# TensorE's routed experts: 36 pairs written out in place of a loop of two, with the experts' names made once

## The chip, the cores and the metric

The kernel runs on one core of a Trainium2 chip. The metric is device time in microseconds (us). The kernel before took 348.24 us as the median of three runs (346.54 to 348.41).

## What is computed

A transformer layer on 4 x 1024 tokens of 128 channels: layer norm and causal attention with a residual, then layer norm and a mixture of experts with a residual.

```
x = x + attention(layernorm(x))
h = layernorm(x)
shared = sum over 2 shared experts of (silu(h @ w1.T) * (h @ w3.T)) @ w2.T
logits = h @ router.T + bias;  top 2 of 8 experts per token, softmax of the two logits as weights
out = x + shared + sum over the token's 2 experts of weight * (silu(h @ w1.T) * (h @ w3.T)) @ w2.T
```

The hidden width of an expert is 256.

## The kernel before

Each engine has its own instruction stream, written out by hand, and the streams meet through counting semaphores. Attention fills the first stretch. The router's choices are made beside it: GpSimd sends each normalised token row to a buffer in device memory (xbuf), sorted by expert and padded so that a slot of 128 rows belongs to one expert. There are 72 slots, handled as 36 **pairs** of slots. Before the routed pairs TensorE computes the shared experts for the first 4 of 8 groups of tokens (the last `down` ends that part); the other 4 groups follow the pairs.

For a pair p the work goes round five engines:

- SyncE loads two slots of 128 rows into `xg` (line 298, in `load_slots`). It may start on pair p only when the transposes of pair p - 2 have read the buffer (semaphore tx) and VectorE's `row_meta(p - 2)` has copied the rows' numbers and weights out of it (semaphore emeta, signalled by line 796). For each slot it reads the row's address from a table into a register first.
- TensorE `x_transpose` (two transposes, L1072) waits for the two loads. ScalarE copies the result (`gT_hi`, L528), VectorE makes the remainder (`gT_lo`, L801).
- TensorE `e_up` (six matmuls, lines 888 to 890 of `product`, three for each slot) multiplies by the weights of the slot's expert. The expert is known only at run time, so the weights' address is computed in registers of TensorE's sequencer.
- ScalarE's silu (L534) and VectorE's product (`e_mul`, L807), then TensorE `h_transpose` (four transposes, L1092), ScalarE's copy `ehT` (L540), and TensorE `e_down` (four matmuls per pair, L1104, which the profile records as eight), again with the expert's address from registers.
- VectorE `y_out` (L817, L818) weights the rows, GpSimd sends them to ybuf (L385).

TensorE's stream puts one pair's turn together as: x_transpose of the next pair, e_up of this one, h_transpose of the one before, e_down of the one before that. Two such turns are one step of a hardware loop of 16 steps (`pe.Fori`, L1124). At its head a step loads one word from a table (`step_wi`, L1109), into which the expert numbers of eight slots are packed, three bits each. Each use of an expert shifts and masks that word again (`expert`). The first three turns and the last ones stand outside the loop. In what follows a pair is even or odd by its number p. The even pairs' transposes stand at the head of a loop step.

Before each use of a register-addressed operand stands `alone(pe)` (L226), an instruction that only increments a semaphore and carries the waits. ScalarE, VectorE, GpSimd and SyncE have loops of two pairs of their own, and the change does not touch them.

Of the kernel before, what the change touches and what calls it, by code (L numbers as in the profile page):

```python
# [14 lines left out]
P = 128  # L15
# [5 lines left out]
def done(n):  # L21

    return n + 1 + CREDIT
# [20 lines left out]
def build(nc, x, small, wall, out, xbuf, ybuf, HID, E):  # L44
# [11 lines left out]
    PAIRS = SLOTS // 2  # L56
# [14 lines left out]
    with ExitStack() as ctx:  # L71
        def sb(name, shape, dt=F32):
            return ctx.enter_context(nc.sbuf_tensor(name, shape, dt))

        def sem(name):
            return ctx.enter_context(nc.semaphore(name))
# [73 lines left out]
        step_wi = sb("step_wi", [1, PAIRS // 2], I32)  # L150
# [8 lines left out]
        ehT = [sb(f"ehT{n}", [P, 512]) for n in range(2)]  # L159
# [9 lines left out]
        def bank(n, cols=512, first=0):  # L169
            return ps[:, n * 512 + first:n * 512 + first + cols]  # L170
# [54 lines left out]
        def alone(eng):  # L225
            eng.sem_inc(S["passed"], 1)  # L226
# [9 lines left out]
        s_xg = [sem(f"s_xg{n}") for n in range(4)]  # L236
# [327 lines left out]
        def _(ve):  # L564
# [174 lines left out]
            def step_table():  # L739
# [4 lines left out]
                by_step = slot_w[:].rearrange("o (i s) -> o i s", s=4)  # L744
                L = PAIRS // 2
                own.link(ve.scalar_tensor_tensor(out=step_w[:], in0=by_step[:, 0:L, 1], scalar=8.0, in1=by_step[:, 0:L, 0],
                                                 op0=ALU.mult, op1=ALU.add))
                for s in range(2, 7):
                    own.link(ve.scalar_tensor_tensor(out=step_w[:], in0=by_step[:, s // 4:s // 4 + L, s % 4], scalar=float(8 ** s),
                                                     in1=step_w[:], op0=ALU.mult, op1=ALU.add))  # L750
                ve.scalar_tensor_tensor(out=step_wi[:], in0=by_step[:, 1:1 + L, 3], scalar=float(8 ** 7), in1=step_w[:],
                                        op0=ALU.mult, op1=ALU.add).then_inc(S["tab"], 1)
# [50 lines left out]
            def e_mul(i, off):  # L803
                p, par = 2 * i + off, off % 2
                ve.wait_ge(S["esilu"], done(p))
                ve.wait_ge(S["eth"], done(p - 2))
                ve.tensor_tensor(slots(ehid[par][:]), slots(esil[par][:]), halves(pair_banks(par), 1),  # L807
                                 ALU.mult).then_inc(S["emul"], 1)

            def y_out(i, off):  # L810
                p, par = 2 * i + off, off % 2
                s = bass.ds(2 * p, 2)
                ve.wait_ge(S["emeta"], done(p))
                ve.wait_ge(S["ysent"], done(p - 2))
                ve.wait_ge(S["ey"], done(p))
                alone(ve)
                ve.tensor_copy(yid[par][:], ids[:, s]).then_inc(S["yid"], 1)  # L817
                ve.tensor_tensor(yrow[par][:], bank(6 + par, 2 * C).rearrange("p (k c) -> p k c", c=C),  # L818
                                 wts[:, s].unsqueeze(2).broadcast_to([P, 2, C]), ALU.mult).then_inc(S["eyout"], 1)
# [13 lines left out]
            with ve.Fori(1, PAIRS // 2 - 1) as i:  # L833
# [7 lines left out]
                y_out(i, 0)  # L841
            L = PAIRS // 2 - 1
            e_mul(L, 1)
            y_out(L, -1)
# [38 lines left out]
        def _(pe):  # L883
            credit(pe, "tx", "eh", "eth", "ey")

            def product(dst, a_hi, a_lo, b_hi, b_lo):

                pe.matmul(dst, a_lo, b_hi, start=True, stop=False)  # L888
                pe.matmul(dst, a_hi, b_lo, start=False, stop=False)  # L889
                return pe.matmul(dst, a_hi, b_hi, start=False, stop=True)  # L890
# [104 lines left out]
            for n in range(NA):  # L995
                b, k = n // TB, n % TB
# [62 lines left out]
                up(g, 3)  # L1059
            down(NB - 1)  # L1060

            def expert(word, off, k):

                return bass.ds(pe.snap((word >> (3 * (2 + 2 * off + k))) & 7), 1)

            def x_transpose(i, off):
                p, par = 2 * i + off, off % 2
                for k in range(2):
                    pe.wait_ge(s_xg[2 * par + k], (i + off // 2 + 1) * 16)
                pe.wait_ge(S["xlo"], done(p - 1))  # L1070
                for k in range(2):
                    last = pe.transpose(bank(0, P, k * P), xg[:, 2 * par + k, 0:C], ident[:])  # L1072
                last.then_inc(S["tx"], 1)

            def e_up(i, off, word):
                p, par = 2 * i + off, off % 2
                pe.wait_ge(S["xlo"], done(p))
                pe.wait_ge(S["emul"], done(p - 2))
                alone(pe)
                for k in range(2):  # L1080
                    ex, c = expert(word, off, k), slice(k * P, (k + 1) * P)
                    w = [w_parts[:, NSH:NX, :, s, :][:, ex, :, :].rearrange("p o m c -> p (o m) c") for s in range(2)]
                    dst = bank(2 + 2 * par + k).rearrange("p (m c) -> p m c", c=P)
                    last = product(dst, gT_hi[par][:, c], gT_lo[par][:, c], w[0], w[1])
                last.then_inc(S["eh"], 1)

            def h_transpose(i, off):
                p, par = 2 * i + off, off % 2
                pe.wait_ge(S["emul"], done(p))
                pe.wait_ge(S["ehT"], done(p - 1))  # L1090
                for j in range(4):
                    last = pe.transpose(bank(1, P, j * P), ehid[par][:, j * P:(j + 1) * P], ident[:])  # L1092
                last.then_inc(S["eth"], 1)

            def e_down(i, off, word):
                p, par = 2 * i + off, off % 2
                pe.wait_ge(S["ehT"], done(p))
                pe.wait_ge(S["eyout"], done(p - 2))
                alone(pe)
                for k in range(2):  # L1100
                    e = expert(word, off, k)
                    for j in range(2):
                        w = w_dn[:, NSH:NX, j * C:(j + 1) * C]
                        last = pe.matmul(bank(6 + par, C, k * C), ehT[par][:, (2 * k + j) * P:(2 * k + j + 1) * P],  # L1104
                                         w[:, e, :].rearrange("p o c -> p (o c)"), start=j == 0, stop=j == 1)
                last.then_inc(S["ey"], 1)

            def step_word(i):
                return pe.value_load(step_wi[0:1, bass.ds(i, 1)])  # L1109

            pe.wait_ge(S["tab"], 1)
            after(pe, "addb", NB - 1)
            x_transpose(0, 0)
            x_transpose(0, 1)
            word = step_word(0)
            e_up(0, 0, word)
            x_transpose(0, 2)
            e_up(0, 1, word)
            h_transpose(0, 0)
            x_transpose(0, 3)  # L1120
            e_up(0, 2, word)
            h_transpose(0, 1)
            e_down(0, 0, word)
            with pe.Fori(1, PAIRS // 2 - 1) as i:  # L1124
                word = step_word(i)
                x_transpose(i, 2)
                e_up(i, 1, word)
                h_transpose(i, 0)
                e_down(i, -1, word)
                x_transpose(i, 3)  # L1130
                e_up(i, 2, word)
                h_transpose(i, 1)
                e_down(i, 0, word)
            L = PAIRS // 2 - 1
            word = step_word(L)
            e_up(L, 1, word)
            h_transpose(L, 0)
            e_down(L, -1, word)
            pe.wait_ge(S["emul"], done(2 * L))
            up(NB, 0)  # L1140
            h_transpose(L, 1)
            e_down(L, 0, word)
            pe.wait_ge(S["ehT"], done(2 * L + 1))
            up(NB, 1)
            e_down(L, 1, word)
            pe.wait_ge(S["emul"], done(2 * L + 1))
            up(NB, 2)
            up(NB, 3)
            pe.wait_ge(S["eyout"], done(2 * L + 1))
            for g in range(NB + 1, NG):  # L1150
                up(g, 0)
                up(g, 1)
# [35 lines left out]
```

## Time and profile before

| | before |
|---|---|
| median of three runs | 348.24 us |
| the profiled execution's own time | 346.43 us |
| its span | 344.7 us |
| PE (TensorE matmul) busy | 313.0 us, 91% of the span |
| DVE (VectorE) busy | 205.4 us, 60% |
| ACT (ScalarE) busy | 158.0 us, 46% |
| POOL (GpSimd) busy | 153.0 us, 44% |
| granted TensorE clock, mean | 0.995 |

### The profile page before, as it was taken

What the parts mean: (1) busy time and instruction counts of PE and PEld (TensorE: products, weight loads), DVE (VectorE), ACT (ScalarE), POOL (GpSimd) and SP (SyncE); (2) the same over time, 40 slices, a digit from 0 to 9 for tenths busy, and PEclk for the clock granted to TensorE, in tenths of its full rate; (3) what the DMA queues carried; (4) which work ended last, traced back from release to release, by engine and by line L of the source; (5) the groups of instructions that cost most, each with busy time, mean ns of one, the idle gap of its engine ahead of it and who ended that gap; (6) DMA issues with size and microseconds to landing.
All of it is one profiled execution on the core that took longest, in us unless ns stands there. A gap on an engine that the chain in (4) does not pass through costs nothing.

```text
span 344.7 us, 7889 instructions
## 1 busy us (share of the span) xinstructions
PE 313.0 (91%) x2018; PEld 256.5 (74%) x2019; DVE 205.4 (60%) x745; ACT 158.0 (46%) x321; POOL 153.0 (44%) x179
## 2 busy tenths in 40 slices
PE   1989889999999989698896999999999999999994
PEld 1667767787787768577675888888888888888884
DVE  5457687667566684548642555555555555456556
ACT  1685777377553644523221544444443544452220
POOL 6100217375555757667000156656656666660000
PEclk9999999999999999899999999999999999999999
DMA  7912231011101101113100132232223232107934
GB/s 206 307 32 61 69 110 54 18 46 34 46 26 39 41 31 48 33 53 108 35 0 17 46 95 78 77 84 84 83 73 89 77 84 73 46 11 209 299 104 122
DMA packets 36773, 27.14 MB, mean 79 GB/s; under 512 B 4354, under 2 KB 33412, under 8 KB 36752
## 3 DMA queue, kind: packets, MB, share of 16 engines
q1 hardware_dynamic: 32400, 18.40, 19.9%
q0 software_dynamic: 4352, 8.47, 7.4%
q8 instruction: 12, 0.20, 0.3%
q14 instruction: 9, 0.07, 0.1%
HBM read 15.23 MB, written 12.14 MB: 79 GB/s over the span
## 4 chain that ended last, share of the span: by engine, by line
PE 76%; DVE 15%; issue 3%; ACT 3%; POOL 1%; DMA 1%; DVEq 0%
PE ps L888 10%; PE ps L1104 9%; PE ps L890 8%; PE ps L889 8%; PE ps L952 7%; PE ps L1029 7%; PE ps L925 5%; PE ps L1092 5%; PE ps L939 4%; PE ps L1072 3%; PE ps L907 2%; PE ps L971 2%; ACT prob L429 2%; DVE nmax L585 2%; PE ps L911 1%
## 5 line engine op out<-in xcount | busy, mean ns | idle before, releaser
L385 POOL DMA_INDIRECT ybuf<-yrow,yid x72 | 70.9, 985 | 75.5 <-DVE yrow L818 61.9
L364 POOL DMA_INDIRECT xbuf<-xrow,pos x64 | 63.1, 986 | 21.2 <-issue 18.0
L807 DVE TENSOR_TENSOR ehid<-esil,ps 128x512 f32<-128x512 f32 x36 | 24.8, 688 | 38.4 <-ACT esil L534 38.4
L534 ACT ACTIVATE esil<-ps 128x512 f32<-128x512 f32 x36 | 21.5, 597 | 44.9 <-PE ps L890 44.9
L501 ACT ACTIVATE sil<-ps 128x512 f32<-128x512 f32 x32 | 19.0, 597 | 48.4 <-PE ps L890 48.4
L952 PE MATMUL ps<-v_sb,pT 128*128 128x129 f32 x288 | 38.6, 279 | 0.0
L1104 PE MATMUL ps<-w_dn,ehT 128*128 x288 | 38.1, 275 | 0.0
L429 ACT ACTIVATE prob<-ps,nmax 128x128 f32<-128x128 f32 (+7 forms) x32 | 23.7, 740 | 29.1 <-DVE nmax L585 29.0
L925 PE MATMUL ps<-xT,yT 128*128 128x512 f32 (+3 forms) x96 | 36.2, 487 | 0.0
L952 PEld LDWEIGHTS ps<-v_sb,pT 128*128 128x128 f32 x288 | 34.8, 192 | 0.5 <-ACT pT L438 0.2
L1104 PEld LDWEIGHTS ps<-w_dn,ehT 128*128 128x128 f32 x288 | 35.1, 192 | 0.1
L371 POOL TENSOR_TENSOR rstd<-veps,mhalf 128x4 f32<-128x4 f32 (+1 forms) x8 | 11.2, 1394 | 53.6 <-DVE veps L612 53.6
L888 PE MATMUL ps<-w_parts,gT_lo 128*128 x72 | 31.7, 441 | 3.3 <-issue 1.7
L888 PE MATMUL ps<-x2h,w_parts 128*128 128x512 f32 x64 | 27.6, 431 | 6.7 <-DVE prob L714 5.3
L890 PE MATMUL ps<-w_parts,gT_hi 128*128 x72 | 28.6, 397 | 0.0
L889 PE MATMUL ps<-w_parts,gT_hi 128*128 x72 | 28.3, 393 | 0.0
L585 DVE TENSOR_REDUCE nmax<-ps 128x1 f32<-128x128 f32 (+7 forms) x32 | 23.8, 748 | 4.8 <-PE ps L926 4.8
L890 PE MATMUL ps<-x2h,w_parts 128*128 128x512 f32 x64 | 25.9, 404 | 0.0
L889 PE MATMUL ps<-x2l,w_parts 128*128 128x512 f32 x64 | 25.8, 403 | 0.0
L594 DVE RECIPROCAL rinv<-ps 128x1 f32<-128x1 f32 x32 | 5.6, 176 | 32.4 <-PE ps L952 32.3
L939 PE MATMUL ps<-ident,prob 128*128 128x128 f32 x144 | 21.5, 276 | 3.3 <-ACT prob L429 2.4
L528 ACT ACTIVATE gT_hi<-ps 128x256 fp32r<-128x256 f32 x36 | 13.8, 384 | 22.6 <-PE ps L1072 22.5
(135 smaller groups left out, 600.1 us busy)
## 6 DMA issues: line engine op xcount, KB each, us to landing
xg<-xbuf SPq DMA_DIRECT2D x72, 65.0 KB, 1.8
raw<-wall SPq DMA_DIRECT2D x10, 256.0 KB, 2.7
xrow<-ybuf SPq DMA_DIRECT2D x8, 256.0 KB, 5.2
out<-x_all SPq DMA_DIRECT2D x8, 256.0 KB, 2.3
x_all<-x SPq DMA_DIRECT2D x3, 512.0 KB, 6.9
w_dn<-wall SPq DMA_DIRECT2D x1, 1280.0 KB, 8.4
ybuf<-yrow,yid POOLq DMA_INDIRECT x72, 2.3
xbuf<-padrow SPq DMA_DIRECT2D x16, 65.0 KB, 2.8
```

What stands on the lines that cost most here:

```text
L364: pl.indirect_dma_start(out=xbuf, out_offset=bass.IndirectOffsetOnAxis(ap=pos[:, g, n:n + 1], axis=0), in_=xrow[k][b % 2][:, tile, :], in_ ...
L385: pl.indirect_dma_start(out=ybuf, out_offset=bass.IndirectOffsetOnAxis(ap=yid[par][:, k:k + 1], axis=0), in_=yrow[par][:, k, :], in_offset ...
L429: act.activation(prob[k % 2][:, 0:(i + 1) * P], bank(2 * (k % 2), (i + 1) * P), ACT.Exp, bias=nmax[:, n:n + 1]).then_inc(S["prob"], 1)
L585: ve.tensor_reduce(nmax[:, n:n + 1], bank(2 * (k % 2), (i + 1) * P), AXX, ALU.max, negate=True).then_inc(S["nmax"], 1)
L807: ve.tensor_tensor(slots(ehid[par][:]), slots(esil[par][:]), halves(pair_banks(par), 1), ALU.mult).then_inc(S["emul"], 1)
L888: pe.matmul(dst, a_lo, b_hi, start=True, stop=False)
L889: pe.matmul(dst, a_hi, b_lo, start=False, stop=False)
L890: return pe.matmul(dst, a_hi, b_hi, start=False, stop=True)
L925: pe.matmul(bank(base, c1 - c0, c0), yT[b % 2][:, q], xT[b % 2][:, c0:c1], start=True, stop=c1 < width)
L939: last = pe.transpose(bank(chunk_bank(c), P, (j - j0) * P), prob[k % 2][:, j * P:(j + 1) * P], ident[:])
L952: last = pe.matmul(bank(6, C + 1), pT[n % 2][:, j * P:(j + 1) * P], v_sb[b % 2][:, j, 0:C + 1], start=j == 0, stop=j == i)
L1104: last = pe.matmul(bank(6 + par, C, k * C), ehT[par][:, (2 * k + j) * P:(2 * k + j + 1) * P], w[:, e, :].rearrange("p o c -> p (o c)"), st ...
```

## The change

TensorE's routed part is written out for all 36 pairs, so that there is no loop counter, no branch and no semaphore target computed in a register. `experts(p)` loads the word for every even pair at a fixed address and makes the two names of a pair as values that both e_up and e_down use. It is called after the next pair's transposes and before e_up. The order of matmuls is the same, and so are the waits. The diff, cut to its core:

```diff
             down(NB - 1)
 
-            def expert(word, off, k):
-
-                return bass.ds(pe.snap((word >> (3 * (2 + 2 * off + k))) & 7), 1)
-
-            def x_transpose(i, off):
-                p, par = 2 * i + off, off % 2
+            names, word = {}, {}
+
+            def experts(p):
+
+                if p < PAIRS:
+                    i, off = p // 2, p % 2
+                    if off == 0:
+                        word[i] = pe.value_load(step_wi[0:1, i:i + 1])
+                    names[p] = [bass.ds(pe.snap((word[i] >> (3 * (2 + 2 * off + k))) & 7), 1) for k in range(2)]
+
+            def x_transpose(p):
+                if p >= PAIRS:
+                    return
+                par = p % 2
                 for k in range(2):
-                    pe.wait_ge(s_xg[2 * par + k], (i + off // 2 + 1) * 16)
+                    pe.wait_ge(s_xg[2 * par + k], (p // 2 + 1) * 16)
...
-            def e_up(i, off, word):
-                p, par = 2 * i + off, off % 2
+            def e_up(p):
+                par = p % 2
...
                 for k in range(2):
-                    ex, c = expert(word, off, k), slice(k * P, (k + 1) * P)
+                    ex, c = names[p][k], slice(k * P, (k + 1) * P)
...
-            def e_down(i, off, word):
-                p, par = 2 * i + off, off % 2
+            def e_down(p):
+                if p < 0:
+                    return
+                par = p % 2
...
                 for k in range(2):
-                    e = expert(word, off, k)
                     for j in range(2):
...
-                                         w[:, e, :].rearrange("p o c -> p (o c)"), start=j == 0, stop=j == 1)
+                                         w[:, names[p][k], :].rearrange("p o c -> p (o c)"), start=j == 0, stop=j == 1)
...
-            def step_word(i):
-                return pe.value_load(step_wi[0:1, bass.ds(i, 1)])
 
             pe.wait_ge(S["tab"], 1)
             after(pe, "addb", NB - 1)
-            x_transpose(0, 0)
-            x_transpose(0, 1)
-            word = step_word(0)
-            e_up(0, 0, word)
...
-            with pe.Fori(1, PAIRS // 2 - 1) as i:
-                word = step_word(i)
-                x_transpose(i, 2)
-                e_up(i, 1, word)
-                h_transpose(i, 0)
-                e_down(i, -1, word)
-                x_transpose(i, 3)
-                e_up(i, 2, word)
-                h_transpose(i, 1)
-                e_down(i, 0, word)
...
+            x_transpose(0)
+            experts(0)
+            for p in range(PAIRS):
+                x_transpose(p + 1)
+                experts(p + 1)
+                e_up(p)
+                h_transpose(p - 1)
+                e_down(p - 2)
```

The first of two places in TensorE's stream is the head of a loop step of the kernel before, from the loop's register set-up to the first matmul of e_up. L1109 is the word, L1069 and L1070 are the waits for `xg`, L888 REGISTER_ALU the shift and mask of the expert's number, the ISA rows compute an address.

```order
L1124 ISA
L1109 TENSOR_LOAD step_wi
L1069 ISA
L1070 ISA [waits s_xg1,s_xg0]
L1072 MATMUL ps<-ident,xg 128x128 [waits s_xlo]
L1072 MATMUL ps<-ident,xg 128x128
L1078 REGISTER_ALU [waits s_xlo]
L888 REGISTER_ALU [waits s_emul]
L888 REGISTER_ALU
L888 ISA
L888 MATMUL ps<-w_parts,gT_lo 128x512
```

The same place in the changed kernel, the turn that transposes an even pair:

```order
L1080 MATMUL ps<-ident,xg 128x128 [waits s_xlo,s_xg1,s_xg0]
L1080 MATMUL ps<-ident,xg 128x128
L1069 TENSOR_LOAD step_wi
L888 REGISTER_ALU [waits s_xlo,s_emul]
L888 REGISTER_ALU
L888 ISA
L888 MATMUL ps<-w_parts,gT_lo 128x512
```

The word's load has moved from ahead of the waits for `xg` to behind them. The shift and mask of e_up still stand at e_up, at the first use of the name, and not where `experts` is called. Four register instructions of the loop are gone here.

The second place is e_down, before (first half of a loop step):

```order
L1098 REGISTER_ALU [waits s_ehT]
L1104 REGISTER_ALU [waits s_eyout]
L1104 ISA
L1104 MATMUL ps<-w_dn,ehT 128x128
L1104 ISA
L1104 MATMUL ps<-w_dn,ehT 128x128
L1104 REGISTER_ALU x2
L1104 ISA
L1104 MATMUL ps<-w_dn,ehT 128x128
L1104 ISA
```

and in the changed kernel:

```order
L1115 ISA [waits s_ehT,s_eyout]
L1115 MATMUL ps<-w_dn,ehT 128x128
L1115 ISA
L1115 MATMUL ps<-w_dn,ehT 128x128
L1115 ISA
L1115 MATMUL ps<-w_dn,ehT 128x128
L1115 ISA
L1115 MATMUL ps<-w_dn,ehT 128x128
```

Here the shifts and masks are gone, and what is left for each matmul is the computation of its address.

## Rows read from the trace of the kernel before

**Rows 1.** The page, busy time by engine; then its chain by engine.

```profile
PE 313.0 (91%) x2018; PEld 256.5 (74%) x2019; DVE 205.4 (60%) x745; ACT 158.0 (46%) x321; POOL 153.0 (44%) x179
...
PE 76%; DVE 15%; issue 3%; ACT 3%; POOL 1%; DMA 1%; DVEq 0%
```

**Rows 2.** Timeline of PE, one loop step: start us, us, engine, line, operation.

```profile
232.33 1.06 PE L1104 MATMUL ps<-w_dn,ehT 128*128 x8
233.22 0.41 PE L1072 MATMUL ps<-ident,xg 128*128 128x128 f32 x2
233.78 0.49 PE L888 MATMUL ps<-w_parts,gT_lo 128*128 x1
...
236.60 0.38 PE L1072 MATMUL ps<-ident,xg 128*128 128x128 f32 x2
236.74 0.48 PE L888 MATMUL ps<-w_parts,gT_lo 128*128 x1
...
239.55 0.43 PE L1072 MATMUL ps<-ident,xg 128*128 128x128 f32 x2
```

**Rows 3.** Sequencer instructions by line: xcount, ns min/median/max, first and last start.

```profile
L1069 PEldq EVENT_SEMAPHORE  x2: 51/51/51, 233.0 to 235.8; - x2
...
L1090 PEldq EVENT_SEMAPHORE  x30: 51/51/51, 202.7 to 294.1; - x30
...
L1124 PEldq COMPARE_BRANCH  x16: 83/220/247, 200.2 to 295.5; - x16
...
L1109 PEldq TENSOR_LOAD <-step_wi x18: 297/303/497, 186.5 to 295.6; - x18
...
L888 PEldq ALU_OP  x2: 36/36/36, 233.5 to 233.6; - x2
```

**Rows 4.** The same wait's instruction in the window 228.3 to 229.5, and PE's timeline there.

```profile
L1069 PEldq EVENT_SEMAPHORE  x1: 51/51/51, 229.4 to 229.4; - x1
...
229.38 1.06 PE L1104 MATMUL ps<-w_dn,ehT 128*128 x8
```

**Rows 5.** Timeline of PE: e_up of pair 3, of pair 5 and of pair 33.

```profile
195.43 0.48 PE L888 MATMUL ps<-w_parts,gT_lo 128*128 x1
...
201.97 0.50 PE L888 MATMUL ps<-w_parts,gT_lo 128*128 x1 [0.25 <-issue]
...
290.80 0.49 PE L888 MATMUL ps<-w_parts,gT_lo 128*128 x1
```

**Rows 6.** Timeline of DVE after the transposes of an even pair (239.55).

```profile
240.18 0.42 DVE L818 TENSOR_TENSOR yrow<-ps,wts 128x256 f32<-128x256 f32 x1
241.03 0.17 DVE L795 COPY ids<-xg 128x2 int32 x1 [0.42 <-issue]
241.14 0.17 DVE L796 TENSOR_SCALAR wts<-xg 128x2 f32 x1
```

**Rows 7.** SyncE's sequencer, lines 294 and 298, window 241.3 to 244.

```profile
L294 SPq EVENT_SEMAPHORE  x1: 17/17/17, 241.3 to 241.3; - x1
...
L298 SPq DMA_DIRECT2D xg<-xbuf x2: 333/335/337, 242.2 to 243.4; - x2
...
DMA to landing us min/median/max: 1.8/1.8/1.8
```

**Rows 8.** A wait for `xg` that did wait: SyncE's issue, the wait, and PEld's timeline behind it.

```profile
L298 SPq DMA_DIRECT2D xg<-xbuf x1: 333/333/333, 187.5 to 187.5; - x1
...
L1070 PEldq EVENT_SEMAPHORE  x1: 1193/1193/1193, 188.1 to 188.1; - x1
...
189.37 0.20 PEld L1072 LDWEIGHTS ps<-ident,xg 128*128 128x128 f32 x2 [0.65 <-issue]
189.86 0.19 PEld L888 LDWEIGHTS ps<-w_parts,gT_lo 128*128 128x128 f32 x1 [0.29 <-issue]
```

**Rows 9.** Instruction queue, whole run (page), then window 0 to 184; PE's waits for "issue".

```profile
q8 instruction: 12, 0.20, 0.3%
...
q8 instruction: 9, 0.15, 0.4%
...
PE ps L888 <- issue: 1.7, 6, 0.6
...
PE ps L1072 <- issue: 1.1, 2, 0.8
```

More of the change, by code:

```diff
@@ L1085, in e_up, with h_transpose @@
                 last.then_inc(S["eh"], 1)
-            def h_transpose(i, off):
-                p, par = 2 * i + off, off % 2
+            def h_transpose(p):
+                if p < 0:
+                    return
+                par = p % 2
                 pe.wait_ge(S["emul"], done(p))
@@ L1093, in h_transpose @@
                 last.then_inc(S["eth"], 1)
-            def e_down(i, off, word):
-                p, par = 2 * i + off, off % 2
+            def e_down(p):
+                if p < 0:
+                    return
+                par = p % 2
                 pe.wait_ge(S["ehT"], done(p))
@@ L1104, in e_down @@
                         last = pe.matmul(bank(6 + par, C, k * C), ehT[par][:, (2 * k + j) * P:(2 * k + j + 1) * P],
-                                         w[:, e, :].rearrange("p o c -> p (o c)"), start=j == 0, stop=j == 1)
+                                         w[:, names[p][k], :].rearrange("p o c -> p (o c)"), start=j == 0, stop=j == 1)
                 last.then_inc(S["ey"], 1)
-            def step_word(i):
-                return pe.value_load(step_wi[0:1, bass.ds(i, 1)])
             pe.wait_ge(S["tab"], 1)
             after(pe, "addb", NB - 1)
-            x_transpose(0, 0)
-            x_transpose(0, 1)
-            word = step_word(0)
-            e_up(0, 0, word)
[L1117 to L1123, printed above, removed]
-            with pe.Fori(1, PAIRS // 2 - 1) as i:
-                word = step_word(i)
-                x_transpose(i, 2)
-                e_up(i, 1, word)
-                h_transpose(i, 0)
-                e_down(i, -1, word)
-                x_transpose(i, 3)
-                e_up(i, 2, word)
-                h_transpose(i, 1)
-                e_down(i, 0, word)
[L1134 to L1139, printed above, removed]
+            x_transpose(0)
[6 more added lines that the diff above has]
+                e_down(p - 2)
+            L = PAIRS - 1
+            pe.wait_ge(S["emul"], done(L - 1))
             up(NB, 0)
-            h_transpose(L, 1)
-            e_down(L, 0, word)
-            pe.wait_ge(S["ehT"], done(2 * L + 1))
+            h_transpose(L)
+            e_down(L - 1)
+            pe.wait_ge(S["ehT"], done(L))
             up(NB, 1)
-            e_down(L, 1, word)
-            pe.wait_ge(S["emul"], done(2 * L + 1))
+            e_down(L)
+            pe.wait_ge(S["emul"], done(L))
             up(NB, 2)
             up(NB, 3)
-            pe.wait_ge(S["eyout"], done(2 * L + 1))
+            pe.wait_ge(S["eyout"], done(L))
             for g in range(NB + 1, NG):
```

## The prediction

> **What bounds the kernel now.** I read the page first. TensorE's array is busy for 91% of the span and holds 76% of the chain that ended last; no other engine comes near [rows 1]. So the time moves only by what the array does not do, or waits for. In the routed part it does nothing that the change takes away, and the order of the matmuls stays. What is left to gain are its gaps, and the chain's own share of "issue" is small, so they had to be looked for in the timeline.
>
> The timeline of one loop step [rows 2] shows them. A turn that transposes an odd pair goes from 236.60 to 239.55, 2.95 us, with the first matmul of e_up 0.14 us behind the transposes. The turn at the head of the step goes from 233.22 to 236.60, 3.38 us, with e_up 0.56 us behind. The matmuls are the same. So a step takes 6.33 us where the array needs 5.90, and the 0.43 us are lost between the transposes and e_up. What stands there are instructions of the sequencer: the shift and mask at 233.5 and 233.6 [rows 3], after the loop's head.
>
> Why is the sequencer late? Its wait for the odd pair's rows ran at 229.4, when the array had just begun the e_down in front of those transposes [rows 4], so some 0.9 us ahead (e_down to transposes is 232.33 to 233.22 [rows 2]). The next two such waits ran at 233.0 and 235.8 [rows 3]: 3.6 us for the half with branch and word, 2.8 for the other, 6.4 together at the one decimal of these rows, so as long as the step. In it the sequencer never stood at a semaphore: its separate waits took 51 ns each, minimum and maximum alike, in 30 turns [rows 3]. It is working all the time. **The loop is bound by TensorE's sequencer**, and the array's own 5.90 us are hidden under it.
>
> **The change part by part.** (a) Gone from a step: the branch, 220 ns, the loop's set-up, the counting and the semaphore targets made in registers (nine instructions) and the seven shifts and masks of e_down. Two neighbouring shifts start 0.1 us apart though each takes 36 ns [rows 3], so I cost a register instruction at 0.1 us. Sixteen of them and the branch make 1.8 us; a few carried waits that now need an instruction of their own. The sequencer's work falls from 6.33 to some 4.5 to 5 us a step, under the array's 5.90. Taken alone, this makes the array the bound, 0.43 us less a step.
>
> (b) The word stays, 303 ns [rows 3], 18 times. It has moved behind the waits for the even pair's rows, ahead of e_up's shift and mask. With a lead of more than 0.4 us it is hidden; without it, it lies bare.
>
> (c) What is late next: the rows of the even pair. Follow them round. The transposes of pair 18 start at 239.55. VectorE first finishes y_out, turns its own loop, and then copies the rows' numbers; line 796 ends at 241.14 + 0.17 = 241.31, 1.76 us after the transposes [rows 6]. SyncE's wait passes at 241.3, its second slot is issued at 243.4 (2.1 us of address reading and issue) [rows 7]. The loads of this window landed 1.8 us after their issue [rows 7], so at 245.2. What the sequencer feels is a little more: where it did wait, the issue was at 187.5 and the wait ended at 188.1 + 1.19 = 189.3 [rows 8], 1.85 us. So the sequencer can pass the wait for pair 20 no earlier than 5.7 us after the transposes of pair 18. Behind that wait the first weights of e_up were loaded 0.52 us later (189.34 to 189.86 [rows 8]). In the changed kernel the word comes between, 0.30 and 0.06 to get to the next instruction: 0.88 us. So e_up behind the even transposes can't start before 5.72 + 0.88 = **6.60 us after the last even transposes**. In the loop of before this wait was already over when the slow sequencer came to it, so it shows nowhere.
>
> Let s be the distance from the even transposes to e_up: at least 0.13 (0.56 less the 0.43), in the loop before 0.56. The next even transposes come 5.77 us after e_up (233.78 to 239.55). The limit makes the next distance 6.60 - 5.77 - s = 0.83 - s. Two steps together therefore take 2 x 5.77 + 0.83 = 12.37 us, whatever the first s is (as it is at least 0.13, they alternate between long and short). That is **6.19 us a step**, against 6.35 (14 steps from pair 5 to pair 33, 201.97 to 290.80 [rows 5]).
>
> (d) The ends. The transposes of pairs 2 and 3 wait for rows that don't come earlier. The word before e_up of pair 1 costs 0.36 there, of which the wait for pair 3 swallows all but nothing; e_up of pair 3 comes some 0.15 us late, by the same 0.88 behind the rows of pair 4. From pair 3 to pair 5 it was 6.54 us before [rows 5], and is 5.9 now. After the last even transposes nothing differs that the array shows.
>
> The sum: first step, -0.65 + 0.15 = -0.5 us. Fourteen steps of -0.16, -2.2 us. VectorE enters its own loop late once, which puts the rows of pair 8 back, +0.2 us. Together **-2.5 us**: 346.43 becomes 343.9 for the profiled execution. Its time stands 1.8 under the median of the runs. The four times known are two at 346.5 and two at 348.3, so I forecast the changed kernel in their middle, 347.4 - 2.5 = **344.9 us**. About 0.5%, 1.7 us, is what a measurement of this kernel can tell from no change.
>
> What hides the rest: ScalarE and VectorE wait on TensorE in every turn (they are at 46% and 60% [rows 1]). SyncE needs 2.1 us for two slots and some 0.4 around them, so about 5.3 us for two pairs with its branch, under 6.19. Should a landing slip by 0.1 us, a step grows by 0.05, 0.7 us in all. Unknown is only how soon the sequencer sees the landing: 1.7 to 2.2 us after issue would bound it, -3.6 to 0 us in all.
>
> For the word's load the Trainium skill (Runtime: NRT & Kernel Launch, the preamble/postamble breakdown) gives another price: about 1.3 us for a TENSOR_LOAD, a register load from device memory. Here the same instruction reads a tile on the chip and takes 303 ns in this trace, so the trace disagrees. By 1.3 us the limit would be 7.6 and a step 6.69, and the change would cost some 5 us; I go by the row.
>
> **Rivals.** *A, the array is the bound.* If emeta, SyncE's issue or the landing come some 0.7 us sooner against the array than I add up, nothing is left of the limit, and the gain is the full 0.43 to 0.65 a step: 95.37 us between pairs 3 and 33 [rows 5] become 15 x 5.90 = 88.5, -6.9 us, 340.5 in the middle of the four times. For it: each link was measured in a loop where nothing pressed. Against it: each is a run of instructions whose lengths hardly vary. 20%.
>
> *B, nothing to measure.* The rows come later still, by 0.2 us or more a link (GpSimd's sends and the loads share the queues, and the landings reach 2.2 us), or the sequencer is no faster than before for a reason that I don't see: the names are not made a pair ahead, since shift and mask stand at e_up all the same. Between -1.5 and +1.5, 347.4. 20%.
>
> *C, slower: the code's supply.* The routed part's instructions are fetched once now, not held in a loop. Before, 12 blocks of code fed TensorE's 2018 matmuls, of which the loop repeated 480 [rows 1, 9]; 1538 in 12 blocks are 128 a block, so 480 more matmuls need 4 blocks and, with their register instructions, 6. The 9 blocks up to 184 us kept one of 16 engines busy for 0.4% x 16 x 184 = 11.8 us, 1.3 us each [rows 9]. If the sequencer stood for each, 6 x 1.3 = 7.8, and the sum is +5.3 us, 352.7. It decides from two stalled blocks on (2.6 against 2.5). Against it: the straight part before took such blocks, and all of PE's waits for "issue" are 1.7 + 1.1 us in the whole run, inside the routed part [rows 9]. The same page of the Trainium skill (Instruction fetch mechanics) calls the crossing of a block mostly hidden; by that rule C is worth nothing, and the trace agrees as far as the straight part goes. 10%.
>
> **The numbers.** My own case has 50%, A 20%, B 20%, C 10%. Faster by over 0.5%: four fifths of my case and A, 60%. Within: the rest of my case and most of B, 29%. Slower: C and a little of B, 11%. The range takes in A and B and leaves C out: 340.0 to 348.6 us.
>
> **What would show it.** In the changed trace: turns of 2.95 us behind odd transposes; even ones of 2.95 and 3.55 by turns, or all near 3.25; the sequencer's wait for xg at the even transposes longer than 51 ns, ended by SyncE's load; the word right behind it, between the transposes and e_up. SyncE's and VectorE's links as long as before. All turns at 2.95 would be A. A wait of 51 ns with e_up still 0.5 us behind would show the sequencer to be the bound still. Gaps of about a microsecond some six times in the routed part, beside packets on q8, would be C.

## The result and the profile after

| | before | changed kernel |
|---|---|---|
| median of 20 runs each, same chip | 347.01 us (345.98 to 348.51) | 349.4 us (347.17 to 351.42) |
| the profiled execution's own time | 346.43 us | 347.17 us |
| its span | 344.7 us | 345.4 us |

The ratio is 1.006, with a 95% interval of 1.0042 to 1.0077. The changed kernel is slower by 0.6%, where a gain of 2.5 us (0.7%) was forecast. Its profiled execution is the fastest of its 20, so the trace below shows the change at its best.

The page of the changed kernel, busy time by engine, the queue of code, and the chain by engine, answers to [rows 1] and [rows 9]:

```profile
span 345.4 us, 7608 instructions
PE 311.9 (90%) x2018; PEld 255.9 (74%) x2018; DVE 205.3 (59%) x745; ACT 158.2 (46%) x321; POOL 153.1 (44%) x179
q8 instruction: 18, 0.29, 0.4%
PE 73%; DVE 15%; issue 4%; ACT 3%; DMA 2%; POOL 1%; SPq 0%; DVEq 0%
```

TensorE's array does the same work. What differs is the code, 18 blocks of TensorE's in place of 12, and the chain: transfers (DMA) hold 2% of it in place of 1%, "issue" 4% in place of 3%.

PE's timeline in the changed kernel, e_up of pair 3, then six turns, then e_up of pair 33 (start, us, engine, line, operation), answers to [rows 2, 5]:

```profile
195.91 0.49 PE L888 MATMUL ps<-w_parts,gT_lo 128*128 x1
...
214.45 0.38 PE L1080 MATMUL ps<-ident,xg 128*128 128x128 f32 x2
214.59 0.48 PE L888 MATMUL ps<-w_parts,gT_lo 128*128 x1
...
217.39 0.38 PE L1080 MATMUL ps<-ident,xg 128*128 128x128 f32 x2
...
220.33 0.38 PE L1080 MATMUL ps<-ident,xg 128*128 128x128 f32 x2
221.20 0.49 PE L888 MATMUL ps<-w_parts,gT_lo 128*128 x1 [0.49 <-issue]
...
224.02 0.38 PE L1080 MATMUL ps<-ident,xg 128*128 128x128 f32 x2
...
226.96 0.38 PE L1080 MATMUL ps<-ident,xg 128*128 128x128 f32 x2
227.09 0.48 PE L888 MATMUL ps<-w_parts,gT_lo 128*128 x1
...
291.14 0.50 PE L888 MATMUL ps<-w_parts,gT_lo 128*128 x1
```

Odd turns take 2.94 us (217.39 to 220.33). The even ones take by turns 2.94 (214.45 to 217.39) and 3.69 (220.33 to 224.02). Two steps, 214.45 to 226.96, take 12.51 us, 6.25 each. That is the pattern forecast, at 6.25 for 6.19.

The sequencer's wait for xg in the routed part, then in the turn of 220.33 (window 217.5 to 220.5), and the word's load. The columns are those of [rows 3]:

```profile
L1078 PEldq EVENT_SEMAPHORE  x29: 51/197/2127, 200.2 to 289.3; - x29
...
L1078 PEldq EVENT_SEMAPHORE  x1: 1344/1344/1344, 218.9 to 218.9; - x1
...
L1069 PEldq TENSOR_LOAD <-step_wi x14: 296/300/307, 200.8 to 284.2; - x14
```

In the kernel before no such wait in the loop took more than 51 ns [rows 3]. Now the sequencer is early and stands for 1344 ns, until the rows of pair 12 have landed, at 220.2. The word comes behind that, as the order had shown.

And yet e_up of pair 3 to e_up of pair 33 takes 95.2 us (195.91 to 291.14), against 95.4 before [rows 5]. What the fast turns gain is lost in a few others. The worst two, in the same trace: PE's timeline around pair 21, the queues from 247.4 to 247.7, the sequencer's wait for xg in the turns of pairs 21 and 16, and SyncE's first load of pair 16 (issued at 229.6) from issue to landing:

```profile
246.06 0.38 PE L1080 MATMUL ps<-ident,xg 128*128 128x128 f32 x2
247.01 0.49 PE L888 MATMUL ps<-w_parts,gT_lo 128*128 x1 [0.57 <-issue]
...
250.25 0.41 PE L1080 MATMUL ps<-ident,xg 128*128 128x128 f32 x2 [0.26 <-issue]
...
253.56 0.38 PE L1080 MATMUL ps<-ident,xg 128*128 128x128 f32 x2
...
q8 instruction: 1, 0.02, 30.9%
...
L1078 PEldq EVENT_SEMAPHORE  x1: 1711/1711/1711, 248.5 to 248.5; - x1
...
L1078 PEldq EVENT_SEMAPHORE  x1: 2127/2127/2127, 231.4 to 231.4; - x1
...
DMA to landing us min/median/max: 3.4/3.4/3.4
```

The transposes of pair 21 came 4.19 us after those of pair 20. SyncE issued their second slot at 246.5, and the wait for it ended at 250.2 (248.5 + 1.71), 3.7 us later, where pair 12 took 1.9. While it was on the way, one packet of 16,384 bytes of code occupied one of the core's 16 DMA engines for 1.49 us. The trace shows what that did. A load raises its semaphore 16 times (288 events for 18 loads of pair 16's first slot's buffer); for this one the trace has 15 of these events (one record is missing), 14 by 248.33, 1.8 us after issue, and the last at 250.16. Pair 16 is the same: a block at 230.4, 15 events of its first slot by 231.46 and the sixteenth at 233.05, 15 of its second (issued at 230.8) by 232.78 and the last at 233.47, where the wait ended. A single part of each load was late, beside a block that held a single engine.

What did the two late loads cost? The turn to pair 16 took 3.66 us for 2.94, so 0.72. The turn to pair 21 is one of the long ones of the pattern, whose e_up waits for word and rows in any case (3.69 at pair 12), so the late load cost 0.50 there, and 0.37 in the next turn (3.31, 250.25 to 253.56). Together that is 1.6 us. The queues over the whole routed stretch, 200.5 to 310, in the changed kernel:

```profile
q8 instruction: 8, 0.13, 0.5%
q14 instruction: 1, 0.01, 0.0%
```

and in the kernel before, which has no packet on q8 there. Its last block ahead of this stretch came at 200.4, with the start of the loop, and no other while the loop ran:

```profile
q0 software_dynamic: 2208, 4.07, 10.9%
q14 instruction: 1, 0.01, 0.0%
```

### The profile page after: what moved, and what is told of

It reads as the page before. It is cut to its first block, busy times and chain, and to the rows that moved or that the text cites. A ratio compares the mean times of both kernels' runs of the same rounds, so it can differ in the third digit from the quotient of the medians.

```text
span 345.4 us, 7608 instructions
## 1 busy us (share of the span) xinstructions
PE 311.9 (90%) x2018; PEld 255.9 (74%) x2018; DVE 205.3 (59%) x745; ACT 158.2 (46%) x321; POOL 153.1 (44%) x179
## 4 chain that ended last, share of the span: by engine, by line
PE 73%; DVE 15%; issue 4%; ACT 3%; DMA 2%; POOL 1%; SPq 0%; DVEq 0%
PE ps L888 9%; PE ps L1115 9%; PE ps L890 8%; PE ps L889 8%; PE ps L952 7%; PE ps L1029 7%; PE ps L925 5%; PE ps L1102 4%; PE ps L939 4%; PE ps L907 2%; PE ps L1080 2%; PE ps L971 2%; ACT prob L429 2%; DVE nmax L585 2%; PE ps L911 1%
## 5 line engine op out<-in xcount | busy, mean ns | idle before, releaser
L888 PE MATMUL ps<-w_parts,gT_lo 128*128 x72 | 31.6, 439 | 3.6 <-issue 3.0
L888 PE MATMUL ps<-x2h,w_parts 128*128 128x512 f32 x64 | 27.7, 432 | 6.9 <-DVE prob L714 5.3
```

## The experiments

All ratios are to the kernel before, run beside it on the same chip. "Distance" is from e_up of pair 3 to e_up of pair 33 in the profiled execution: 95.4 us before, 95.2 changed.

| kernel | median us (lowest to highest, runs) | ratio, 95% interval | distance us |
|---|---|---|---|
| rows_early | 343.71 (342.96 to 344.83, 6) | 0.9916 (0.9887 to 0.9944) | 91.9 |
| addr_first | 341.78 (341.44 to 343.52, 6) | 0.9871 (0.9840 to 0.9902) | 90.6 |
| word_first | 347.85 (345.97 to 351.27, 12) | 1.0008 (0.9983 to 1.0034) | 95.9 |
| loop_feed_early | 345.9 (345.19 to 347.52, 12) | 0.9976 (0.9954 to 0.9999) | 95.3 |
| all_early | 340.2 (339.7 to 342.32, 6) | 0.9809 (0.9775 to 0.9842) | 89.5 |
| names_each_use | 349.19 (345.84 to 353.04, 12) | 1.0033 (1.0000 to 1.0067) | 97.1 |
| loop4 | 345.83 (344.48 to 347.91, 12) | 0.9955 (0.9931 to 0.9978) | 92.7 |
| loop4_feed_early | 340.94 (339.87 to 342.64, 6) | 0.9825 (0.9791 to 0.9859) | 88.6 |
| loop4_filled | 344.84 (344.03 to 346.22, 10) | 0.9949 (0.9922 to 0.9977) | 92.6 |
| loop4_filled_out | 345.73 (344.86 to 347.16, 10) | 0.9969 (0.9941 to 0.9997) | 94.1 |

### Give the rows slack, one link at a time

**addr_first**: the changed kernel, with SyncE's two address reads ahead of its waits.

```diff
+                rows = [sp.value_load(slot_ri[0:1, bass.ds(2 * p + k, 1)], ...) for k in range(2)]
                 sp.wait_ge(S["tx"], done(p - 2))
                 sp.wait_ge(S["emeta"], done(p - 2))
                 for k in range(2):
-                    r = sp.value_load(slot_ri[0:1, bass.ds(2 * p + k, 1)], ...)
                     q = 2 * par + k
-                    sp.dma_start(xg[:, q, :], xbuf[bass.ds(r, P), :]).then_inc(s_xg[q], 16)
+                    sp.dma_start(xg[:, q, :], xbuf[bass.ds(rows[k], P), :]).then_inc(s_xg[q], 16)
```

> The changed kernel, with SyncE's reading of the two row addresses ahead of its waits, so that the second load is issued some 0.7 to 1.0 us after the release in place of 2.06. Theory 1: the limit falls from 6.6 to about 5.5, as much as with the rows early; ratio about 0.985, the same turns. Theory 2: 0.995 or more. Theory 3: 1.006.

PE's timeline, e_up of pairs 3 and 33:

```profile
193.59 0.48 PE L889 MATMUL ps<-w_parts,gT_lo 128*128 x1
...
284.23 0.48 PE L889 MATMUL ps<-w_parts,gT_lo 128*128 x1
```

The distance falls to 90.6 us, and the time to 1.3% under the kernel before. The link that the prediction had put at 2.1 us of SyncE's work was indeed on the path, and most turns now take the 2.94 to 2.95 us that the array needs (15 steps of 5.89 are 88.4).

**rows_early**: the changed kernel, with VectorE's copy of the rows' numbers and weights for the next pair ahead of y_out. Its loop is rotated by that, and its last step peeled.

```diff
-            with ve.Fori(1, PAIRS // 2 - 1) as i:
-                row_meta(i, 2)
+            with ve.Fori(1, PAIRS // 2 - 2) as i:
                 x_rest(i, 2)
                 e_mul(i, 1)
+                row_meta(i, 3)
                 y_out(i, -1)
-                row_meta(i, 3)
                 x_rest(i, 3)
                 e_mul(i, 2)
+                row_meta(i, 4)
                 y_out(i, 0)
...
```

> The changed kernel, with VectorE's row_meta of the next pair ahead of y_out, so that SyncE is released about 1.0 us sooner after the even transposes. Theory 1 (the rows of the even pair come last: a limit of 6.6 us from even transposes to e_up, and blocks of code on the same DMA engines that now and then put a load 0.9 to 1.4 us back): the limit falls to about 5.7, under the array's 5.9 + 0.1; turns of 2.95 us throughout, but for up to five turns with a block of code beside the load, which lose 0 to 1 us each. About 341.5 us where the kernel before has 346.5, ratio 0.985. Theory 2 (the written-out code costs by itself: the sequencer stands at each block): the turns still lose a microsecond at each block, wherever the rows are, ratio 0.995 or more. Theory 3 (the sequencer is still the bound): no change from 1.006.

The direction is right, the size about half of what was expected (0.9916 for 0.985). Its trace has late rows again. The landings of xg from 197 to 295 us (in these views the profile knows the landing of a quarter to a half of the loads):

```profile
DMA to landing us min/median/max: 1.7/1.9/3.8
```

Three of its turns take 3.46, 3.75 and 3.78 us (pairs 16, 17 and 35).

**word_first**: the changed kernel, with the names of a pair made ahead of its transposes, so that the word's load stands before the wait for the rows.

```diff
-                x_transpose(p + 1)
                 experts(p + 1)
+                x_transpose(p + 1)
```

> The changed kernel, with the word's load ahead of the next pair's transposes and their waits. Theory 1: the limit falls by the word's 0.36, from 6.6 to 6.24, so that s and the next s together are 0.5 in place of 0.96: two steps take 0.46 us less, 3.2 us over 14 steps, ratio about 0.997; blocks of code still cost what they cost. Theory 2 and 3: within 0.5 us of the changed kernel, 1.006.

Where no load is late, the distance s from even transposes to e_up alternates between 0.14 us and 0.36 to 0.57. Over two turns of this kind that is 0.50 to 0.71, in the mean 0.61, where the changed kernel has 0.83 to 1.09, in the mean 0.95. So step (b) of the prediction was right: the word lay bare on the path. The time hardly shows it. The landings of xg, same window as above:

```profile
DMA to landing us min/median/max: 1.7/1.9/3.8
```

The turns to pairs 7, 8, 16, 21 and 34 take 3.69, 3.65, 4.04, 3.62 and 4.43 us in place of 2.94 to 3.3. With 0.61 in two turns a step should take (2 x 5.77 + 0.61) / 2 = 6.08 us and the distance 5.9 + 14 x 6.08 = 91.0; it is 95.9. The late turns cost some 5 us, which ate the gain.

### The same feed for the loop of before

**loop_feed_early**: the kernel before with the edits of rows_early and addr_first.

> The kernel before, loop and all, with both changes to the feed of rows (row_meta ahead of y_out, addresses ahead of the waits). Theory 1, with the loop bound by TensorE's sequencer: nothing changes, steps of 6.33 us, ratio 0.998 to 1.002. If rows were what bound the kernel before too, it would gain up to 0.43 us a step, 6 us, 0.983.

PE's timeline of one loop step (L1082 is the transposes):

```profile
232.01 0.41 PE L1082 MATMUL ps<-ident,xg 128*128 128x128 f32 x2
232.56 0.49 PE L898 MATMUL ps<-w_parts,gT_lo 128*128 x1
...
235.38 0.38 PE L1082 MATMUL ps<-ident,xg 128*128 128x128 f32 x2
...
238.33 0.43 PE L1082 MATMUL ps<-ident,xg 128*128 128x128 f32 x2
```

The step is 6.32 us (232.01 to 238.33) as before, 3.37 for the turn with the branch and 2.95 for the other, and e_up still stands 0.55 us behind the transposes. Earlier rows do nothing here, since the sequencer bounds this loop. The same two edits are worth 0.2% here, and 1.3% of the time where the sequencer has less to do (loop4 below, 0.9955 to 0.9825).

**all_early**: the changed kernel with rows_early, addr_first and word_first together.

> The changed kernel with all three: row_meta ahead of y_out, addresses ahead of SyncE's waits, the word ahead of the transposes. Theory 1: the rows are ready 2 us before they are asked for, so that even a load that a block of code puts back by 1.5 us is hidden: turns of 2.95 us throughout, 95.4 us from e_up of pair 3 to that of pair 33 become 88.5, ratio 0.980 to 0.983. Theory 2 (the sequencer itself stands at a block of code): some turns still longer by 0.3 to 1 us at a block although the rows are there; ratio 0.985 or more.

The ratio is 0.9809, the distance 89.5 us. From pair 5 on every turn but three takes 2.94 to 2.96 us, what the array needs, although the blocks of code are still fetched. Slack in the feed swallows them, with the exception of two places near 203 and 218 us. VectorE's waits from 200 to 225 in this kernel (line waited for, us in total, times, longest):

```profile
DVE yid L818 <- POOLq L393: 5.1, 6, 1.5
```

There it waited for GpSimd's sends of earlier results to have landed. The turns to pairs 7, 8 and 13 (3.19, 3.39 and 3.39 us) lost 1.1 us together.

### Fewer sequencer instructions without new code

**loop4**: the kernel before with a loop of eight steps of four turns, in which the names made for e_up are kept for e_down, in three pairs of four. For that e_up makes the names of both its slots ahead of its first matmul.

```diff
-            with pe.Fori(1, PAIRS // 2 - 1) as i:
-                word = step_word(i)
...
+            with pe.Fori(0, PAIRS // 4 - 1) as j:
+                kept = {}
+                for h in range(2):
+                    i = 2 * j + 1 + h
+                    word = step_word(i)
+                    x_transpose(i, 2)
+                    kept[2 * h + 1] = e_up(i, 1, word)
+                    h_transpose(i, 0)
+                    e_down(i, -1, word, kept.get(2 * h - 1))
+                    x_transpose(i, 3)
+                    kept[2 * h + 2] = e_up(i, 2, word)
+                    h_transpose(i, 1)
+                    e_down(i, 0, word, kept.get(2 * h))
...
```

> The kernel before, with a loop of 8 steps of four turns in place of 16 of two, the names of two pairs in four kept for e_down: half the branches and fewer shifts, but hardly more code, so no more blocks than before. The feed of rows is as in the kernel before. Theory 1: the sequencer's work falls to some 5.7 us for two turns, the rows of the even pair set 6.06 (the word is ahead of their wait), and no block stands in their way: 15 x 0.3 = 4.4 us less, ratio 0.986 to 0.990, against 1.001 for the written-out kernel with the word first, which has the same limit and seven blocks. Theory 2 without collisions (written-out code costs nothing by itself and the loss lay elsewhere): the same 1.001 as that kernel.

The page's queues for this kernel from 200.5 to 300 us, and its e_up of pairs 3 and 33:

```profile
q8 instruction: 1, 0.02, 0.1%
...
197.38 0.49 PE L888 MATMUL ps<-w_parts,gT_lo 128*128 x1
...
290.10 0.49 PE L888 MATMUL ps<-w_parts,gT_lo 128*128 x1
```

The gain is smaller than expected (0.9955 for 0.986 to 0.990). Its steps take about 6.19 us for the 6.06 expected, and no turn in the steady part is longer than 3.43 us. The rows of the even pairs are last here too: the last part of pair 14's second slot landed at 227.44, and the sequencer passed the wait for it at 227.47. Behind that wait the first product of e_up starts at 228.30, 0.83 us later (0.98 in the changed kernel), though the word is no longer there, since the register instructions of both names are. So the limit is 6.5 to 6.75 us, about that of the changed kernel. The distance of 92.7 us is also what the forecast of the change comes to (95.4 - 0.65 - 2.2 + 0.2), but by luck: the forecast had the word behind the wait, and this kernel has shifts and masks there. What it shows is the pace of such a limit with no code fetched in the loop; its one block came at 202.3.

**loop4_feed_early**: loop4 with rows_early and addr_first.

> The loop of four turns with both changes to the feed of rows. Theory 1: neither rows nor blocks are left, the array is the bound but for what the sequencer lacks: turns of 2.95 us, ratio 0.980 to 0.983, and a spread of times no wider than that of the kernel before. If the loop's sequencer work is more than 5.9 us for two turns, it stays at 0.985 or above with 51 ns waits.

0.9825 and 88.6 us of distance, the array's pace from end to end. Now nothing but the array bounds the routed part, with a loop still in place.

### A repeat of the changed kernel

**names_each_use** was meant to undo one half of the change: the code written out, but each name made anew wherever it is used.

```diff
-                    names[p] = [bass.ds(pe.snap((word[i] >> (3 * (2 + 2 * off + k))) & 7), 1) for k in range(2)]
...
+            def name(p, k):
+                return bass.ds(pe.snap((word[p // 2] >> (3 * (2 + 2 * (p % 2) + k))) & 7), 1)
...
-                    ex, c = names[p][k], slice(k * P, (k + 1) * P)
+                    ex, c = name(p, k), slice(k * P, (k + 1) * P)
```

> The changed kernel with the names made again at each use, in e_down too: eight register instructions more for two turns, 0.8 us of the sequencer's work, which is then about 5.5 us, under the array's 5.9. Theory 1: sharing the names bought nothing, the time is that of the changed kernel, 1.003 to 1.009. If the sequencer were still near the bound, it would be slower by up to 0.3 us a step, 1.015 or more.

It undid nothing. The compiler shared the equal expressions of this code without a loop, and the program has as many instructions as the changed kernel, 7608 executed in both, with as many shifts and masks. So the half "names made once" could not be taken away in this manner, and what it is worth alone wasn't measured. As a repeat the kernel is useful: equal instructions gave 349.19 us here and 349.4 there, runs from 345.84 to 353.04, and a profiled distance of 97.1 us where the first had 95.2. The landings of xg:

```profile
DMA to landing us min/median/max: 1.8/1.9/3.4
```

Eleven of its turns take 3.5 us or more, where the changed kernel's first trace has eight. What the blocks cost is a matter of which loads they happen to meet.

### Blocks of code alone

So far blocks came only together with TensorE's code written out. The last pair of kernels separates them. **loop4_filled** is loop4 with 12 instructions for each pair that only increment a semaphore, on ScalarE behind gT_hi and on GpSimd behind its sends.

```diff
                 act.activation(gT_hi[par][:], bank(0, 2 * P), ACT.Copy).then_inc(S["xhi"], 1)
+                for _ in range(12):
+                    alone(act)
...
                                           oob_is_err=False).then_inc(s_yw[2 * par + k], 16)
+                for _ in range(12):
+                    alone(pl)
```

> The loop of four turns (345.83 us), with 12 instructions that only increment a semaphore added to each pair on ScalarE (behind the copy gT_hi) and 12 on GpSimd (behind the two sends), all inside the loops that these engines have. TensorE's stream is that of the loop of four turns. It is the control of the next kernel. Twelve such instructions should take 0.6 to 1.2 us of a turn of 3.08 us on an engine busy for less than half of it. Both theories: no code packet of 16,384 bytes inside the routed stretch (at most one at its edge), no load of rows later than 2.2 us, first product of pair 3 to that of pair 33 in 92.7 to 94.5 us, time 345 to 349 us. If ScalarE's fillers reach silu or the copy ehT, the steps are longer than 6.17 us by the same amount each, and the next kernel is to be compared with this one alone.

**loop4_filled_out** has the same instructions, but the loops of these two engines are written out.

```diff
-            with pl.Fori(0, PAIRS // 2 - 1) as i:
+            for i in range(0, PAIRS // 2 - 1):
...
-            with act.Fori(0, PAIRS // 2 - 1) as i:
+            for i in range(0, PAIRS // 2 - 1):
```

> The same instructions as the control with its fillers, but ScalarE's and GpSimd's loops of two pairs written out, so that their code is fetched in about 4 to 6 packets of 16,384 bytes inside the routed stretch; TensorE's, VectorE's and SyncE's streams are unchanged, loops as before. Theory 1 (code packets share the DMA engines with the loads of rows, and a load they meet lands 1 to 2 us late, which a turn that waits for rows loses): loads later than 2.2 us reappear, each over a code packet, one to four of them, and the time between pair 3 and pair 33 is 1 to 4 us over the control's; median ratio to the control 1.003 to 1.012. Rival (the late loads come from TensorE's own stream being written out, or from chance, and code packets of other engines do nothing): no late load, 0 +- 0.4 us against the control, or slightly less, since two loops' register instructions are gone. If TensorE stands by itself behind a packet of another engine's code, without a late load, that would be a third way.

The control, queues of code from 200.5 to 300, and its waits of PE from 200 to 292 us:

```profile
q8 instruction: 1, 0.02, 0.1%
q14 instruction: 1, 0.01, 0.0%
...
PE ps L892 <- issue: 0.5, 3, 0.2
```

The kernel with the two loops written out, the same views, then PE's timeline at pair 7:

```profile
q14 instruction: 11, 0.09, 0.4%
q8 instruction: 1, 0.02, 0.1%
...
PE ps L1076 <- DMA xg<-xbuf: 0.3, 1, 0.3
PE ps L892 <- issue: 0.2, 1, 0.2
...
204.66 0.43 PE L1076 MATMUL ps<-ident,xg 128*128 128x128 f32 x2 [0.29 <-DMA xg<-xbuf]
```

The fillers themselves cost nothing (distance 92.6 for 92.7). Ten more packets of code come with the written-out loops, of 8,192 bytes and 0.3 to 0.8 us each, 5.3 us of one engine's time in all, where the changed kernel's seven between 200 and 291 us held one for 8.1. The packets are half as large as the expectation took them to be. Each has one block of TensorE's code, at the start of its loop. TensorE's, VectorE's and SyncE's instructions are the same in both kernels. The distance grows by 1.5 us. The medians differ by 0.9 us, as do the lowest runs (0.8) and the highest (0.9), though the two intervals overlap. Pair 7's second load was issued at 201.3, and its transposes were still waiting for it shortly before 204.66. Code packets ran at 202.2, 202.8 and 204.1. The control's load for that pair held nobody up. A second one is pair 22's: its second slot, issued at 249.1, was complete 2.4 us later, with a code packet at 250.0, the sequencer passed the wait at 251.55, as it landed, and the turn took 3.24 us. That is theory 1 in sign, at the lower end of its size (in the medians just under it): a kernel gets slower by packets of code alone, and two late loads stand beside them. It isn't all of it: GpSimd's sends landed up to 4.3 us after issue here and up to 3.4 in the control, and turns between 276 and 283 us lost 0.1 to 0.2 us each with no late load. Whether these engines stood at a block themselves stays open.

## Why the prediction was wrong

**(a) The loop is bound by TensorE's sequencer: right.** loop_feed_early gained 0.2% from two edits that are worth 1.3% in loop4, where the sequencer has less to do, and loop4 itself sped the loop up with fewer instructions on it and the same feed of rows. In the changed kernel the sequencer stands at the wait for xg.

**(b) The word lies bare behind the wait: right.** word_first took s over two turns from 0.95 to 0.61 in the mean, 0.34 for the 0.36 that the prediction had.

**(c) The rows of the even pair are late next: right, and nearly in size.** The limit was put at 6.60 us from one pair of even transposes to the e_up behind the next. It measures 6.75 (214.45 to 221.20) and 6.76 (220.33 to 227.09). The step is 6.25 us for 6.19. VectorE's link held, SyncE's held, and the 0.15 lie behind them. From 214.45 on, the second slot was issued 3.85 us after the transposes for the 3.87 taken, the wait ended 1.92 us after the issue for 1.85, and e_up came 0.98 us behind the wait for 0.88. In 14 steps 0.06 us each are 0.8 us. It is an upper end, since most long turns further on take 3.52 to 3.66 us for the 3.69 here.

**The step that failed is the landing taken as a constant.** The prediction had each load land 1.8 us after issue and bounded the doubt by 1.7 to 2.2 us, the rows of a kernel whose routed part fetches no code. In the changed kernel loads took up to 3.7 us (pair 21, issue to the end of the wait), in word_first and rows_early up to 3.8. Two late loads cost 1.6 us in the profiled run. With the 0.8 of (c) this is 2.4, where 2.5 is missing: the distance was forecast at 92.7 us and is 95.2. The remaining 0.7 us by which the span got longer lies ahead of pair 3 (0.5) and behind pair 33 (0.4), which the change hardly touches, less 0.1 in between. The median of the 20 runs is a further 2.2 us over the profiled one. That blocks meet more loads in a slower execution would explain it, and names_each_use, whose profiled distance is 1.9 us longer with as many instructions, fits that. But one of the 20 executions has a trace, so this part isn't shown.

The evidence that the blocks do it: in the late loads one part of 16 is late, while a code packet holds one engine. word_first and loop4 have the word ahead of the rows' wait and the same feed of rows, and word_first has the lower limit (mostly 6.24 to 6.47 us where no load is late), yet its distance is 3.2 us longer and its ratio 1.0008 for 0.9955, with intervals that don't meet; it has the blocks and the late turns. The changed kernel is 2.5 us over loop4, of which some 0.8 is pace (6.25 us a step for 6.19) and 1.6 the two late loads. In the six kernels with TensorE's code written out, 46 of the 408 loads from 184 us on had a code packet running beside their own, and 36 of these were complete more than 2.4 us after issue, of the other 362 seven (a late load has somewhat more time to meet a packet). loop4_filled_out gets slower by packets alone. And in all_early and addr_first, where the rows are early, the same blocks cost 1 to 2 us in the whole routed part. What was not tried is TensorE's own seven blocks added to a kernel whose TensorE loops, so their full price rests on these comparisons.

**Rival C had the sign and the wrong place.** It priced the blocks, six at 1.3 us, by a sequencer that stands at each, gave that 10%, and dismissed it because the straight part before showed no such stall. The six or seven blocks did come, at 1.0 to 1.5 us each. TensorE's sequencer isn't seen to stand at them: the turn around the block at 216.4 (214.45 to 217.39) took 2.94 us. On that the Trainium skill (Runtime: NRT & Kernel Launch, Instruction fetch mechanics), which calls the crossing of a block mostly hidden, agrees with the trace. The cost lies with another transfer. That term was missing: what a block does to a load that has just become the last thing TensorE waits for. The prediction made the rows critical in (c) and counted the blocks in C, and never put the two together.

**Rival A** (array bound, 340.5 us) is what all_early and loop4_feed_early are, at 340.2 and 340.94: the price of the full gain was right, and it took two or three more edits to have it. **Rival B's** reason, landings that vary, was nearest to the truth, but bounded by 2.2 us, and it looked to GpSimd's sends for the cause. Sends and loads do not share queues, as it said: the loads' 3.86 MB (58 of 65 KB) from 200.5 to 310 are all on q1, the sends are on q0.

The version to keep is all_early (340.2 us, 1.9% under the kernel before) or loop4_feed_early (340.94 us, 1.8%), whose runs overlap. Both beat the two kernels of this study.

## What to carry to other kernels

A sequencer-bound loop hides every lateness under its own pace: before unrolling it, work out which input is last at the new pace and give that input slack (addresses read ahead of the waits, buffers released early), since alone neither edit may pay. Written-out code can cost again, in blocks of 16 KB on the DMA engines that also carry the data. Price a block by what it may delay, above all a small load on the critical path. Where a longer loop body removes as many sequencer instructions as are needed, it gives the same time without the blocks (here loop4_feed_early beside all_early).

## What the runs showed of the hardware

- In the changed kernel a packet of 16,384 bytes of code held one of 16 DMA engines for 1.0 to 1.5 us, and loads of 65 KB that met one in the written-out kernels took up to 3.4 to 3.8 us in place of 1.8, all parts but one on time in the two looked at (pairs 16 and 21).
- A separate semaphore instruction's duration held its wait in the changed kernel (1344, 1711, 2127 ns). In all_early there was a hole of 1.25 us (216.85 to 218.10) in front of one of 51 ns, so 51 ns alone is no proof that nothing was waited for. In the kernel before it was the even pace of the sequencer that bore this reading out, and loop_feed_early that showed it.
- Register instructions of 36 ns start about 0.1 us apart [rows 3], and it is this distance that adds up to a bound.
